# Layer two's gather: ready tables instead of register arithmetic, and rows handed over two groups at a time

### What does this kernel compute?

```python
def _L1_gnn_ref(x, edge_index, W_l, b_l, W_r, gamma, beta):
    src = edge_index[0]
    dst = edge_index[1]
    agg = jax.ops.segment_sum(x[src], dst, num_segments=N)
    deg = jax.ops.segment_sum(jnp.ones_like(src, dtype=x.dtype), dst, num_segments=N)
    mean = agg / jnp.maximum(deg, 1.0)[:, None]
    out = mean @ W_l.T + b_l + x @ W_r.T
    ...
```

### What does the change do?

The packed code keeps only the ring place and the block (`place * 64 + block`), and three more tables are made beside it, in other partitions of the same room: `pair_after`, how many pairs of groups must have landed (16 bits), `pair_row`, where the rows lie in the ring (as an offset in elements), and `pairs_through`, now 16 bits. TensorE loads `pair_after` and `pair_row`, eight values at a time, and uses them without dividing. `load_bounded`, whose `s_assert_within` put two instructions (L143, an arithmetic one and an assertion) on each loaded value of SyncE and TensorE, is gone. SyncE waits for two groups at once, raises `landed` and `freed` once per two, and POOL waits before even groups only. TensorE no longer waits for `acc_done`.

```diff
--- before.py
+++ after.py
@@ -44,8 +44,9 @@
 NW2 = NG + NT
 PQ, PU = 12, 8
 RING_GROUPS = PQ * PU
-OF_PLACE, OF_GROUP = 64, 64 * 128
-CODES = OF_GROUP * (NG + 1)
+OF_PLACE = 64
+CODES = OF_PLACE * RING_GROUPS - 1
+RU = 8
 MAGIC = 12582912.0
 SIGN_FROM = 20
 EPS = 1e-5
@@ -131,16 +132,11 @@
         chains[kind].eng = eng
         return chains[kind]
 
-    def load_values(eng, table, first, count, top_value):
+    def load_values(eng, table, first, count, top_value, low=0):
 
         return nc.values_load_multi_w_load_instructions(table[0:1, bass.ds(first, count)], engines=[eng.engine],
-                                                        min_val=0, max_val=top_value,
+                                                        min_val=low, max_val=top_value,
                                                         skip_runtime_bounds_check_because="the tables are clamped where they are made")[1]
-
-
-    def load_bounded(eng, table, first, count, low, high):
-
-        return [nc.s_assert_within(v, low, high) for v in load_values(eng, table, first, count, high)]
 
     counts_d = nc.dram_tensor("degree_counts", (2, ABREAST, HI * LOW), F32, kind="Internal").ap()
     rows_a_d = nc.dram_tensor("rows_by_src_a", (EA + W1, ED + 1), F32, kind="Internal").ap()
@@ -161,8 +157,10 @@
     iota_f = sbuf(top, "iota_f", [128, 128])
     table_room = sbuf(top, "table_room", [128, NW2], I32)
     pair_code = table_room[0:1, :]
+    pair_after = table_room[32:33, :].bitcast(U16)[:, 0:NW2]
+    pair_row = table_room[64:65, :]
+    pairs_through = table_room[96:97, :].bitcast(U16)[:, 0:NW2]
     logits = table_room[0:P, 0:NT * EXPERTS].bitcast(F32)
-    pairs_through = sbuf(top, "pairs_through", [1, NW2], I32)
     unsorted = sbuf(top, "unsorted", [1, 1], I32)
     deg_in = sbuf(top, "deg_in", [P, NT])
     mean = sbuf(top, "mean", [P, NT])
@@ -258,9 +256,9 @@
             if base is not None:
                 ch.step(dve.tensor_scalar(base[:, q * h:(q + 1) * h], ps[:, 1 + q, 0:h], float(P), None, ALU.mult))
         for q, bank in ((0, 3), (1, 0)):
-            ch.step(dve.scalar_tensor_tensor(out=row[:, q * h:(q + 1) * h], in0=win_f[0:1, q * h:(q + 1) * h],
+            ch.step(dve.scalar_tensor_tensor(out=row[0:1, q * h:(q + 1) * h], in0=win_f[0:1, q * h:(q + 1) * h],
                                              scalar=float(width), in1=ps[0:1, bank, 0:h], op0=ALU.mult, op1=ALU.add))
-        ch.step(dve.tensor_scalar(tab_s, row[:, 0:nw], float(edges), None, ALU.min))
+        ch.step(dve.tensor_scalar(tab_s, row[0:1, 0:nw], float(edges), None, ALU.min))
 
     def sort_pe(pe, tools, nw):
 
@@ -308,20 +306,26 @@
         dve.sem_inc(counted)
         dve.wait_ge(summed, 3)
         h = NW2 // 2
-        of_pair = cum[0:1, 0:NW2]
-        turn = cum_at[0:1, 0:NW2]
+        group, turn, block = cum[:, 0:NW2], cum_at[:, 0:NW2], row[:, 0:NW2]
+
+        def less_turns(ring):
+
+            ch.step(dve.tensor_scalar(turn, group, -(ring - 1) / 2, 1.0 / ring, ALU.add, ALU.mult))
+            ch.step(dve.tensor_scalar(turn, turn, MAGIC, -MAGIC, ALU.add, ALU.add))
+            ch.step(dve.scalar_tensor_tensor(out=turn, in0=turn, scalar=-float(ring), in1=group, op0=ALU.mult, op1=ALU.add))
+
         for q in range(2):
-            ch.step(dve.tensor_copy(row[:, q * h:(q + 1) * h], ps[0:1, 1 + q, 0:h]))
-        ch.step(dve.tensor_tensor(of_pair, win_f[0:1, 0:NW2], row[:, 0:NW2], ALU.subtract))
-        ch.step(dve.scalar_tensor_tensor(out=row[:, 0:NW2], in0=of_pair, scalar=float(OF_GROUP), in1=row[:, 0:NW2], op0=ALU.mult, op1=ALU.add))
-        ch.step(dve.tensor_scalar(turn, of_pair, -(RING_GROUPS - 1) / 2, 1.0 / RING_GROUPS, ALU.add, ALU.mult))
-        ch.step(dve.tensor_scalar(turn, turn, MAGIC, -MAGIC, ALU.add, ALU.add))
-        ch.step(dve.scalar_tensor_tensor(out=of_pair, in0=turn, scalar=-float(RING_GROUPS), in1=of_pair, op0=ALU.mult, op1=ALU.add))
-        ch.step(dve.scalar_tensor_tensor(out=row[:, 0:NW2], in0=of_pair, scalar=float(OF_PLACE), in1=row[:, 0:NW2], op0=ALU.mult, op1=ALU.add))
-        ch.step(dve.tensor_scalar(pair_code, row[:, 0:NW2], float(OF_GROUP), None, ALU.add))
+            ch.step(dve.tensor_copy(block[:, q * h:(q + 1) * h], ps[:, 1 + q, 0:h]))
+        ch.step(dve.tensor_tensor(group, win_f[:, 0:NW2], block, ALU.subtract))
+        ch.step(dve.tensor_scalar(turn, group, 0.5, 0.75, ALU.mult, ALU.add))
+        ch.step(dve.tensor_scalar(pair_after, turn[32:33, :], MAGIC, -MAGIC, ALU.add, ALU.add))
+        less_turns(RU)
+        ch.step(dve.tensor_scalar(pair_row, turn[64:65, :], 2.0 * D, None, ALU.mult))
+        less_turns(RING_GROUPS)
+        ch.step(dve.scalar_tensor_tensor(out=pair_code, in0=turn[0:1, :], scalar=float(OF_PLACE), in1=block[0:1, :], op0=ALU.mult, op1=ALU.add))
         for q, bank in ((0, 3), (1, 0)):
-            ch.step(dve.scalar_tensor_tensor(out=pairs_through[:, q * h:(q + 1) * h], in0=win_f[0:1, q * h:(q + 1) * h],
-                                             scalar=1.0, in1=ps[0:1, bank, 0:h], op0=ALU.add, op1=ALU.add))
+            ch.step(dve.scalar_tensor_tensor(out=pairs_through[:, q * h:(q + 1) * h], in0=win_f[96:97, q * h:(q + 1) * h],
+                                             scalar=1.0, in1=ps[96:97, bank, 0:h], op0=ALU.add, op1=ALU.add))
 
     def pairs_pe(pe, tools, cum_at):
 
@@ -336,9 +340,9 @@
         pe.matmul(ps[0:NT, 0, 129:131], ident[0:NT, 0:NT], col[0:NT, 0:2], start=False, stop=True).then_inc(summed, 1)
         pe.wait_ge(counted, 3)
         for q, bank in ((0, 1), (1, 2)):
-            pe.matmul(ps[0:1, bank, 0:h], ones[0:NT, 0:1], cum[0:NT, q * h:(q + 1) * h], start=True, stop=True)
+            pe.matmul(ps[:, bank, 0:h], ones[0:NT, :], cum[0:NT, q * h:(q + 1) * h], start=True, stop=True)
         for q, bank in ((0, 3), (1, 0)):
-            mm = pe.matmul(ps[0:1, bank, 0:h], ones[0:NT, 0:1], cum_at[0:NT, q * h:(q + 1) * h], start=True, stop=True)
+            mm = pe.matmul(ps[:, bank, 0:h], ones[0:NT, :], cum_at[0:NT, q * h:(q + 1) * h], start=True, stop=True)
         mm.then_inc(summed, 1)
 
     def rank_edges(dve, ch, hi, before, mask, rank, pos_f, pos):
@@ -570,7 +574,7 @@
 
         dst_tools = (None, sbuf(ctx, "d_cnt", [Q, NT]), sbuf(ctx, "d_tot", [Q, NT]),
                      sbuf(ctx, "d_first", [Q, NT]), sbuf(ctx, "d_col", [64, 8]), sbuf(ctx, "d_col_i", [64, 2], I32),
-                     XT[:, 0:NW2], XT[0:1, NW2:2 * NW2], win_f, pqkv, sem("d_counted"), sem("d_summed"))
+                     XT[:, 0:NW2], XT[:, NW2:2 * NW2], win_f, pqkv, sem("d_counted"), sem("d_summed"))
         dst_cum_at = XT[:, 2 * NW2:3 * NW2]
         src_b_tools = dst_tools[:-2] + (sem("b_counted"), sem("b_summed"))
         src_b_sums, src_b_summed = ctxn[:, 0:64], sem("src_b_summed")
@@ -1318,7 +1322,7 @@
     s56 = ExitStack()
     agg = sbuf(s56, "agg", [128, (NT + 1) * TS])
     deg_1 = sbuf(s56, "deg_1", [P, NT])
-    U, RU, LATE = 16, 8, 5
+    U, LATE = 16, 2
     pw_in = sbuf(s56, "pw_in", [128, RING_GROUPS * 4], I32)
     pairs_in = [sem(f"pairs_in{q}") for q in range(PQ)]
 
@@ -1722,7 +1726,7 @@
         pg = psum(ctx, "pg", 4)
         pv = psum(ctx, "pv", 1)
         numbers = psum(ctx, "g_numbers", 1)[:, 0, 0:P]
-        rows_in = [sem(f"rows_in{s}") for s in range(RU)]
+        rows_in = [sem(f"rows_in{s}") for s in range(RU // 2)]
         hot_ready, win_summed, acc_done, v_ready, v_added = (sem(s) for s in ("g_hot_ready", "g_win_summed", "g_acc_done", "g_v_ready", "g_v_added"))
         w_turned, w_stored = sem("g_w_turned"), sem("g_w_stored")
         landed, freed = sem("g_landed"), sem("g_freed")
@@ -1732,13 +1736,9 @@
 
             return (code % OF_PLACE).with_bounds(min_val=0, max_val=NT)
 
-        def group_after(code):
-
-            return code // OF_GROUP
-
         def place_of(code):
 
-            return (code // OF_PLACE % 128).with_bounds(min_val=0, max_val=RING_GROUPS - 1)
+            return (code // OF_PLACE).with_bounds(min_val=0, max_val=RING_GROUPS - 1)
         fold_in, fold_pe, fold_dve, h_ready, h_stored, y_ready, y_added = (
             sem("m_" + s) for s in ("fold_in", "fold_pe", "fold_dve", "h_ready", "h_stored", "y_ready", "y_added"))
         FOLD_IN = 16 * (4 + 8 + 2)
@@ -1763,14 +1763,14 @@
                     sp.dma_start(dst[:, j * HD:(j + 1) * HD], bcast_rows(a["L1_mix_" + name], P)).then_inc(m_in, 16)
             load_rows(sp, wn[:], a["L1_gnn_W_r"]).then_inc(m_in, 16)
 
-            for g in range(NG):
-                sp.wait_ge(rows_in[g % RU], (g // RU + 1) * 32)
+            for two in range(NG // 2):
+                sp.wait_ge(rows_in[two % (RU // 2)], (two // (RU // 2) + 1) * 64)
                 sp.sem_inc(landed, 1)
-                f = g - LATE
-                if f >= 0 and f < NG - RU:
-                    if f % 8 == 0:
-                        through = load_bounded(sp, pairs_through, f, 8, 1, NW2)
-                    sp.wait_ge(win_summed, through[f % 8])
+                f = two - LATE
```

(25 more changed lines are left out.)

### What does the profiler show before the change?

One profiled execution on the slowest core, in us unless ns is written; L12 is line 12 of the kernel. 1 busy time (PEld: TensorE's weight loads), 2 busy tenths in 40 slices (PEclk: granted clock), 3 DMA queues, 4 the chain that ended last, 5 costly groups with the idle time before them and its releaser, 6 DMA issues. The chain is left out here.

```text
span 7102.0 us, 61605 instructions
## 1 busy us (share of the span) xinstructions
PE 3702.1 (52%) x15984; PEld 2719.3 (38%) x15984; DVE 3381.3 (48%) x6423; ACT 775.8 (11%) x1790; POOL 3452.9 (49%) x3683
## 2 busy tenths in 40 slices
PE   0001111111111649599899856666655555656896
PEld 0000000000000216499878633434344444435785
DVE  9843222222222984688862445555543333346313
ACT  8100000000000042200022300000000000003232
POOL 2767777777676000000601266666666666650353
PEclk9999999999999999799999977777877777676898
DMA  4333333333332000088900233333333333322224
GB/s 110 98 91 96 92 96 92 97 92 96 92 95 84 0 2 1 1 291 279 318 18 1 68 89 89 92 90 90 91 90 89 91 89 89 89 80 77 64 72 153
DMA packets 572489, 662.15 MB, mean 93 GB/s; under 512 B 197300, under 2 KB 430580, under 8 KB 571918
## 3 DMA queue, kind: packets, MB, share of 16 engines
q0 software_dynamic: 140640, 350.92, 16.5%
q1 hardware_dynamic: 294296, 198.59, 9.9%
q10 hardware_dynamic: 137238, 108.92, 5.2%
HBM read 518.48 MB, written 139.66 MB: 93 GB/s over the span
## 5 line engine op out<-in xcount | busy, mean ns | idle before, releaser
L1784 POOL DMA_INDIRECT rows<-projected_rows,pw_in x1564 | 1497.8, 958 | 887.6 <-issue 439.1
L2043 PE MATMUL pg<-rows,hot 128*125 x3328 | 1120.0, 482 | 912.0 <-DVE agg L1796 395.9
L708 POOL DMA_INDIRECT rows_by_src_a<-ring,pos_src x1216 | 1187.7, 977 | 482.4 <-issue 475.5
L1059 PE MATMUL pqkv<-hots 128*126 128x450 bf16 x1042 | 458.6, 595 | 1506.3 <-issue 952.9
L2043 PEld LDWEIGHTS pg<-rows,hot 128*125 128x125 f32 x3328 | 736.7, 236 | 1283.0 <-issue 1172.4
L1796 DVE TENSOR_TENSOR agg<-agg,pg 125x256 f32 x832 | 347.5, 418 | 1190.8 <-remote 752.3
L1059 PEld LDWEIGHTS pqkv<-hots 128*126 128x126 bf16 x1042 | 193.0, 216 | 1772.6 <-issue 1036.2
L734 DVE TENSOR_TENSOR hots<-pctx,src_low 128x1800 bf16<-128x1800 f32 x131 | 264.8, 2022 | 962.2 <-remote 704.3
L1208 POOL DMA_INDIRECT z_rows<-in_L_gnn_z_in,z_idx x50 | 70.1, 1402 | 1100.8 <-ACTq L1168 1065.7
L1870 DVE SCALAR_TENSOR_TENSOR hot<-pw_in,m_block_first,g_numbers 128x250 f32<-128x250 f32 x832 | 393.0, 472 | 119.7 <-issue 75.5
L734 DVE TENSOR_TENSOR hots<-pctx,XT 128x1800 bf16<-128x1800 f32 x131 | 264.0, 2015 | 316.0 <-remote 250.1
(11 more groups left out here) (484 smaller groups left out, 5824.6 us busy)
## 6 DMA issues: line engine op xcount, KB each, us to landing
ring<-in_edge_attr SPq DMA_DIRECT2D x142, 704.0 KB
XT<-rows_by_src_a ACTq DMA_DIRECT2D x252, 387.0 KB, 3.9
win<-rows_by_src_b SPq DMA_DIRECT2D x112, 387.0 KB
rows<-projected_rows,pw_in POOLq DMA_INDIRECT x1564
rows_by_src_a<-ring,pos_src POOLq DMA_INDIRECT x1216
XT<-moe_results SPq DMA_DIRECT2D x25, 448.0 KB
e_w<-in_L_ffn_W SPq DMA_DIRECT2D x16, 512.0 KB
R<-in_x SPq DMA_DIRECT2D x1, 5600.0 KB
```

The source lines that it names most:

```text
L708: pool.indirect_dma_start(rows_a_d if c < CA else rows_b_d, bass.IndirectOffsetOnAxis(ap=pos_src[:, c:c + 1].bitcast(U32), axis=0), ring4[ ...
L1059: mm = pe.matmul(pqkv[0:ABREAST * HI, which, 0:ABREAST * LOW], hots[:, o + LO + j * HI:o + LO + (j + ABREAST) * HI], hots[:, o + j * LOW:o ...
L1784: pool.indirect_dma_start(rows[:, (2 * (g % RU) + r) * D:(2 * (g % RU) + r + 1) * D], None, proj_d, bass.IndirectOffsetOnAxis(ap=pairs_of( ...
L2043: mm = pe.matmul(pg[0:P, s % 4, 0:D], hot[:, ((s % 4) * 2 + r) * P:((s % 4) * 2 + r + 1) * P], rows[:, bass.ds(place_of(codes[g]) % RU * ( ...
```

### What were the times without the change?

| | |
|---|---|
| timed runs | 5616.26, 5616.68, 5623.99 us |
| span of the profiled execution | 7102.0 us |
| gather stage in it (first to last matmul of L2043) | 4069.9 to 6373.0 us |
| busy in the span: PE, DVE, ACT, POOL | 3702.1, 3381.3, 775.8, 3452.9 us |
| POOL indirect loads of the gather (L1784) | x1564, 1497.8 us busy, 887.6 us idle before them |
| PE matmuls of the gather (L2043) | x3328, 1120.0 us busy |
| DVE: build `hot` (L1870), add to `agg` (L1796) | x832 each, 393.0 and 347.5 us busy |
| mean granted TensorE clock | 0.895 of full speed |

### What was expected?

POOL's indirect loads were taken to bound the gather: 1955 us of about 2,320 us. Of some 380 us of stall in the profile, 90 us was counted as saved from 5,617 us: 5,527 us, range 5,200 to 5,625.

### Faster or slower?

Run time stayed within half a per cent, up by 0.33%.

The changed kernel takes 5635.94 us in the median of seven runs (5630.85 to 5642.37), against 5616.68 us before (seven runs, 5612.16 to 5623.99). The ratio is 1.0033, with a 95% interval of 1.0023 to 1.0042: 19 us slower.

A forecast was written before the change was run, and what follows sets the result against it.

The forecast's parts named there:

- POOL's issue of indirect loads bounds the gather stage: Gather stage: 1564 loads at 0.95 us with 0.30 us gaps make 1955 us of about 2,320 us.
- TensorE and DVE have slack there: Gather stage: at POOL's pace, four matmuls take 1.1 us a window, followed by a gap.
- the stall that was to be won: Gather stage: SyncE frees late every eight groups; 380 us in the profiled execution, 90 us counted as saved in timed runs.
- this case: Gather stage: POOL's gaps and the stalls are largely the recording's, little to win; called somewhat likelier, no separate chance given.
- POOL's 0.30 us gaps might be the recording's: POOL's 2,780 gathers and scatters: gaps of at least 830 us, with the stalls, explain most of the 1,485 us.
- The 1485 us: Whole kernel: the difference between the profile's span of 7,102 us and the timed runs' 5,617 us.
- freeing by twos should cost POOL nothing: Gather ring: it still holds eight groups and SyncE still looks two groups ahead of landing, so no cost to POOL.
- the 3 us of the prediction: Making of the tables: a few more vector operations, costing some 3 us.
- that counter case: Gather stage: stall only under recording, freeing by twos costs 0.03 us a group, tables 3 us: 5,643 us; slower given 0.08.

### Why was the prediction wrong?

The prediction forecast 5,527 us, at most 5,625, by a stall of SyncE that would go. The kernel got slower, 5635.94 us against 5616.68, mainly because the changed rhythm makes POOL's indirect loads collide more often with DVE's operations on two SBUF tiles: 10.8 of the 17.2 us by which the gather's loads stretch further in the traces.

**What was right.** POOL's issue of indirect loads bounds the gather stage, at 0.946 us and a gap of 0.30 us each. In the executions near the timed length POOL's 1564 loads stretch over 1981.0 us before and 1998.2 us after, of which 1948 us is that pace. TensorE and DVE have slack there. So the operations that the change took off them could not show in the time as a saving.

**The failed step: the stall that was to be won.** The prediction took 382.6 us of POOL's waiting for SyncE from a profiled execution of 7102 us, traced it to SyncE's eight arithmetic operations and eight assertions (up to 0.7 us each), and counted 90 us of it as real. When the unchanged kernel was profiled again, in 5617.61 us, the same operations took 0.035 and 0.018 us at the median and 0.048 at the most, and POOL waited for SyncE 11.5 us in all. There was next to nothing to win. The long execution had TensorE's sequencer disturbed as well (65 of 832 of its arithmetic operations over 0.3 us, none in the other), so it was not a habit of SyncE's code. Why that one execution was long stays open. The prediction named this case, but gave the point and nearly the whole range to the other.

**The failed support for it.** It weighed that POOL's 0.30 us gaps might be the recording's, so that POOL without recording would issue faster. The recorded executions of 5616 and 5641 us, as long as the timed runs, have the same 0.30 us gaps, so neither the gaps nor the length come from recording as such. The 1485 us lay elsewhere: the gather's first load came at 4047.0 us in the long execution and at 2897.4 us in the short one, 1150 us of it, before the stage the change acts in; the stage itself took some 340 us less.

**The failed step on the other side: "freeing by twos should cost POOL nothing".** It costs in two ways, and the first is the main one.

The main cause of the slowdown is that POOL's indirect loads collide more with DVE's operations that read two SBUF tiles. A load that starts 0.05 us after the mixer norm's gain multiplication takes 1.46 us instead of 0.95. With pairs started two by two, when rows have landed, and answered by a TensorE with other delays, DVE reaches that multiplication 0.05 us before a load in 20 of 50 tiles; before the change, in none. In all, long loads took 28.0 us above the usual 0.946 instead of 17.1, which is 10.8 us (unrounded) of lateness on the bounding engine; the loads that overlap this one multiplication took 13.4 us above the usual instead of 3.5. That these operations of DVE are the cause was tried: with their width cut to a sixteenth or an eighth (most of the normalization left out), the changed kernel fell from 1.0033 to 0.9987 of the time before, POOL's loads took 23.0 us less in all, and the stretch from the first to the last became 24.8 us shorter. The kernel before gains by the same cut too, but less: to 0.9979, with 14.8 us less of loads. With the cut in both kernels the change costs 0.08%, give or take 0.13%, about 4.5 us, instead of 0.33%.

The phase, not the number of operations, decides. The handing over by twos with the old register arithmetic also held a phase from tile to tile, but there a load started together with the multiplication (0.015 us ahead to 0.005 us behind) in 23 of 50 tiles and was not lengthened: that kernel took 1.0015 of the time before (1.0006 to 1.0024). The tables with the old handing over took 1.0004 (0.9995 to 1.0013), with a load 0.05 us behind the multiplication in 2 tiles. Both together took 1.0033. With the tables and `landed` raised for each group, but places freed by twos, it was 1.0013 (1.0004 to 1.0022), with 5 such tiles, and the long loads took 21.3 us above the usual. The traces show how the offsets move, one execution of each kernel; why exactly the tables turn an offset of zero into one of 0.05 us is not shown by an experiment of its own. TensorE's changed sequencer times are a candidate that no run tried.

The second way is the start. POOL fills eight places with 16 loads and then waits for the first place to come free. That wait grew from 4.07 to 9.22 us, 5.1 us. Two parts can be read. The first place came free 1.96 us after TensorE's first matmul of the gather started (2919.3 to 2921.26) and now comes 4.6 us after it (2927.8 to 2932.36), since now the second group must be done with too; and TensorE started 24.4 us after POOL's first load instead of 21.9, of which 1.7 us lie between its first register load and that matmul (6.6 instead of 4.9 us), where the new tables are read. With `landed` by ones and `freed` by twos the wait was 9.67 us, with the tables alone 7.67, with twos alone 6.45, so both halves of the change have a share. How much of it is the change's is not settled: in the two kernels with the norm's operations cut the waits were 6.66 and 5.02 us, only 1.6 apart, since TensorE there started 22.4 and 22.2 us after POOL's first load.

**The rest.** The first load of the gather started 5.9 us later in this pair of traces. It is not laid to the change with certainty: the other kernels with the new tables started it at 2895.1, 2897.1 and 2899.7 us, and those with the old ones at 2897.4, 2895.5 and 2889.6. The means lie 4.6 us apart (the changed kernel's 2903.3 counted in), with a spread of 8 us on either side, so a cost here is neither shown nor ruled out. The making of the tables did cost 2.8 us more on DVE (in the traces after and before, 0.9 us late at its first steps and 3.7 at its end), near the 3 us of the prediction, but the scatter on POOL beside it ended 0.7 us earlier than before, so it did not reach the end of that stage.

**The range.** Its top, 5,625 us, left out the named counter case of 5,643 us, although the argument for the stall being the recording's had been called the likelier one. The measured 5,636 us lies beside that counter case by luck: its price was 0.03 us of waiting for each group, some 23 us in all, while the gaps between POOL's loads grew by 6.5 us in all, most of it once, at the start, and the loads themselves by 10.8.

### What carries over to other kernels?

Before costing a stall from a profiled execution, compare its length with the timed runs. Here it was a quarter longer, and the stall seen in it was absent from all the others; the pace of the bounding engine was the safer base. Where an engine that only issues gathers is the bound, removing instructions from the engines it feeds need gain nothing, while a change of their rhythm can move its loads against DVE's two-input SBUF operations: look at the durations above the median, not at the median, which was 946 ns in both kernels. The collisions are also a cost that was there to win before the change: with those operations narrowed the kernel before took 0.9979 of its time. When a ring is freed in bigger pieces, price the first wrap of the ring apart from the steady state.

### What did the runs show of the hardware?

Register loads from the 16-bit tables took about three times as long as those from 32-bit ones. SyncE's load of eight values took 523 ns at the median from the 32-bit table and 1653 ns from the 16-bit one. TensorE had loads of four 32-bit values at 334 ns; afterwards they alternate between eight 32-bit and eight 16-bit values, 765 and 2101 ns at the median. From the trace after, the loads by sequencer, and TensorE's address arithmetic:

```profile
L137 PEldq TENSOR_LOAD <-table_room x208: 760/1454/2154, 2921.2 to 4885.7; - x104
L137 DVEq TENSOR_LOAD <-table_room x208: 342/346/355, 2921.2 to 4891.0; - x104
L137 SPq TENSOR_LOAD <-table_room x97: 1648/1653/1856, 2921.2 to 4885.0; - x97
```

```profile
L2041 PEldq FUSED_REGOPS  x1664: 37/44/56, 2924.4 to 4905.8; - x185
```

The same rows of the kernel before, in the execution of 5617.61 us:

```profile
L136 PEldq TENSOR_LOAD <-table_room x208: 330/334/522, 2914.4 to 4869.0; - x104
...
L143 PEldq ALU_OP  x832: 34/34/42, 2915.0 to 4869.9; - x167
L143 PEldq SEQ_ASSERT  x832: 18/18/28, 2915.1 to 4870.0; - x167
```

```profile
L2043 PEldq FUSED_REGOPS  x1664: 46/122/208, 2915.9 to 4882.6; - x185
```

For eight pairs TensorE's sequencer saves 16 times 0.078 us and 8 times 0.052 us, 1.66 us, and pays 2.87 us for its loads instead of 0.67, 2.2 us more. So the ready tables did not even make TensorE's sequencer cheaper. POOL's pace hides that once the stage runs, but these loads stand ahead of TensorE's first matmul. The slower load comes with the narrower type and with another partition of the table at once, and no run parted the two: TensorE's 32-bit table lies in partition 64 and its eight loads took about twice four of the old ones, which speaks for the type.

Two engines that read SBUF at once delayed each other by an amount that depends on which began first: a load of POOL that began 0.05 us after a DVE multiplication of two SBUF tiles took 1.46 us instead of 0.95, and where both began together the load kept its 0.95 us and the multiplication took 0.72 us instead of 0.68.
